# A pipeline of ten attention units in another order, and the residual h added on TensorE instead of GpSimd

## What was changed

Residual: GpSimd's `residual_h` and its vectors go. TensorE adds the high and the low half of h, each multiplied by an identity in fp32r, to the sum in PSUM, 16 matmuls of 128x128 in a step; VectorE adds the bias b2 from a broadcast row. Weights: pieces 12 to 15 are split ahead of the steps, and steps 0 to 3 split two pieces each in place of 4, 3, 3 and 2. Pipeline: unit 9 is computed ahead of step 0's feed-forward part and no longer between its first products; its transposes use the common banks. One pass of elu moves from VectorE to GpSimd, and orders within the queues differ.

```diff
-        STEP_PIECES = (range(12, 16), range(16, 19), range(19, 22), range(22, 24))
         def late_pieces(q):
-            return STEP_PIECES[q] if q < len(STEP_PIECES) else ()
+            return range(min(EARLY + 2 * q, PIECES), min(EARLY + 2 * q + 2, PIECES))
...
@@ gpsimd
+            def elu_low(g):
+                pool.wait_ge(s_eluexp, g + 1)
+                nc.gpsimd.tensor_scalar(elu_t[:, g % 2, :], elu_t[:, g % 2, :], 1.0, -1.0, ALU.min, ALU.add)\
+                    .then_inc(s_elum, 1)
...
-            def residual_h(q, f):
-                pool.wait_ge(q_nT, 2 * q + f + 1)
-                pool.wait_ge(q_agg, 2 * q + 2)
-                affine(graph(q), layer(q), f, g1r, b1r, q_h, 4 * q + 2 * f, normed(q, f))
...
             for q in range(STEPS):
...
-                residual_h(q, 0)
                 inverse_deviation(1, first_half, q_var2, 2 * q + 1, q_rstd2)
...
-                residual_h(q, 1)
...
@@ vector
             def elu(g):
-                nc.vector.tensor_scalar(elu_t[:, h % 2, :], elu_t[:, h % 2, :], 1.0, -1.0, ALU.min, ALU.add)\
-                    .then_inc(s_elum, 1)
...
             def feed_forward_residual(q, f):
                 dve.wait_ge(q_y, 2 * q + f + 1)
-                dve.wait_ge(q_h, 4 * q + 2 * f + 2)
-                nc.vector.tensor_tensor(ps_y[:, f, :], ps_y[:, f, :], x[:, a, rows, :].rearrange("p i n -> p (i n)"),
-                                        ALU.add).then_inc(q_r2, 1)
+                out = ps_y[:, f, :].rearrange("p (i d) -> p i d", i=2)
+                nc.vector.tensor_tensor(out, out, ffb2[:, l:l + 1, :].to_broadcast([P, 2, D]), ALU.add).then_inc(q_r2, 1)
...
             invert(7)
-            keep_first_turned(7)
+            keep_vector_turned(7)
             norm(0)
+            invert(8)
             norm_end(0)
+            elu(6)
+            keep_vector_turned(8)
             gat_first_terms(0)
             first_own_terms(0)
-            invert(8)
-            elu(6)
-            keep_first_turned(8)
             prepare(0)
             elu(7)
             make_mask(3, range(2, NB))
             clear_diagonal(3)
+            masked(9)
+            shifts(9)
             attention_inverse(0)
...
             h_lo_part(0, 1)
-            masked(9)
-            shifts(9)
             invert(9)
-            keep_first_turned(9)
             norm(1)
...
@@ scalar
             bends(0)
+            elu_exp(7)
             exps(0)
-            elu_exp(7)
+            for i in range(NB):
+                keep_xl2(1, i)
             keep_turned(0)
-            keep_xl2(1, 0)
-            keep_xl2(1, 1)
-            keep_h(0, 0)
-            keep_xl2(1, 2)
-            keep_xl2(1, 3)
-            keep_h(0, 1)
             bend(9)
             for i in range(NB):
                 exponent(9, i)
-            for j in range(1, NB):
-                gat_keep_turned(9, j)
+            gat_keep_turned(9, 0)
+            gat_keep_turned(9, 1)
+            keep_h(0, 0)
+            gat_keep_turned(9, 2)
+            gat_keep_turned(9, 3)
+            split_hi(range(12, EARLY))
+            keep_h(0, 1)
...
@@ tensor
+            def add_h(q, i):
+                for k in range(DB):
+                    for h in (h_hi, h_lo):
+                        nc.tensor.matmul(ps_y[:, i // 2, (i % 2) * D + k * P:(i % 2) * D + (k + 1) * P],
+                                         h[:, k, i * P:(i + 1) * P], ident_r[:], start=False, stop=False)
...
+            project_two(1, range(NB))
             turn_weights(0, range(0, 2))
+            row_two(1)
             turn_weights(0, range(2, NB))
             attend(0)
-            project_two(1, range(0, 2))
+            weights_two(1, range(0, 2))
             turn_n(0, 0)
-            project_two(1, range(2, NB))
+            weights_two(1, range(2, NB))
+            attend_two(1)
             turn_n(0, 1)
-            row_two(1)
-            for f in range(2):
-                for c in range(2):
-                    first_product(0, c, (f,))
-            first_product(0, 2)
-            weights_two(1)
-            attend_two(1)
             for q in range(STEPS):
...
                 hi_products(q, 0)
+                add_h(q, 0)
                 hi_products(q, 2, range(0, FB // 4))
+                add_h(q, 2)
                 lo_products(q, 0)
                 hi_products(q, 1)
+                add_h(q, 1)
...
                 hi_products(q, 3)
+                add_h(q, 3)
                 lo_products(q, 3)
```

More of the change, by code:

```diff
@@ L102, in graph_kernel @@
         ident = sb("ident", [P, P])
+        ident_r = sb("ident_r", [P, P], F32R)
         off_diag = sb("off_diag", [P, P], BF16)
@@ L138, in graph_kernel @@
         beta_w = sb("beta_w", [P, L - 1, 2])
-        g1r = sb("g1r", [P, L, D])
-        b1r = sb("b1r", [P, L, D])
+        ffb2 = sb("ffb2", [P, L, D])
         g2r = sb("g2r", [P, L, D])
@@ L186, in graph_kernel @@
         spare = [x[:, a].rearrange("p i d -> p (i d)") for a in range(B)]
-        b2_in = spare[0][:, 0:L * D]
         att2 = spare[1][:, 0:2 * D].rearrange("p (j d) -> p j d", j=2)
@@ L245, in row_of, with turned @@
             return ps_two[:, 0] if k == UNIT_OF_TWO[1] else ps_row[:, k % 2]
-        def turned(k, j):
-            return ps_agg[:, j % 2] if k == UNIT_OF_TWO[1] else gat_ps_turn[:, j % 2]
+        def turned(j):
+            return gat_ps_turn[:, j % 2]
         def ff_bank(c):
@@ L301, in graph_kernel @@
         q_const = sem("q_const")
-        q_b1r = sem("q_b1r")
+        q_ident = sem("q_ident")
         q_beta_w = sem("q_beta_w")
@@ L328, in graph_kernel @@
         q_hlo = sem("q_hlo")
-        q_h = sem("q_h")
         q_ff = sem("q_ff")
@@ L355, in graph_kernel, with vector_tiles @@
         N_CONST = 5
-        SMALL, VECTORS = 4, 6
+        SMALL, VECTORS = 4, 4
+        def vector_tiles(k):
+            return {UNIT_OF_TWO[0]: (0, 2), UNIT_OF_TWO[1]: ()}.get(k, (0,))
         def wait_turned(engine, k, j):
-            if j == 0:
-                engine.wait_ge(s_wtT0, k + 1)
+            by_vector = sum(len(vector_tiles(n)) for n in range(k))
+            if j in vector_tiles(k):
+                engine.wait_ge(s_wtT0, by_vector + vector_tiles(k).index(j) + 1)
             else:
-                engine.wait_ge(s_wtT, (NB - 1) * k + j)
+                engine.wait_ge(s_wtT, NB * k - by_vector + len([n for n in range(j + 1) if n not in vector_tiles(k)]))
         def wait_turned_read(engine, k, j):
@@ L429, in _ @@
                 sp.dma_start(dst[:], t[name]).then_inc(q_small, 16)
-            for dst, name in ((b1r, "beta1"), (g1r, "g1"), (g2r, "g2"), (b2r, "beta2")):
+            for dst, name in ((ffb2, "ff_b2"), (g2r, "g2"), (b2r, "beta2")):
                 broadcast(dst[:].rearrange("p l d -> p (l d)"), t[name].rearrange("l d -> (l d)"), q_const)
-            broadcast(b2_in, t["ff_b2"].rearrange("l d -> (l d)"), q_const)
             load_adj(2, range(2, NB))
@@ L435, in _ @@
             broadcast(att_w.rearrange("p l j d -> p (l j d)"), t["attn_w"][1:L].rearrange("l d -> (l d)"), q_const)
+            load_weights(range(STAGES, STAGES + NB))
             load_adj(3, range(0, 2))
-            load_weights(range(STAGES, 12))
+            load_weights(range(STAGES + NB, EARLY))
             load_adj(3, range(2, NB))
-            load_weights(range(12, PIECES))
+            load_weights(range(EARLY, PIECES))
             for b in range(B):
@@ L489, in inverse_deviation, with affine @@
                     .then_inc(done, 1)
-            def affine(a, l, f, gains, shifts, done, before, data=None):
+            def affine(a, l, f, gains, shifts, done, before):
                 rows = x[:, a, 2 * f:2 * f + 2, :]
-                data = rows if data is None else data
-                nc.gpsimd.tensor_tensor(rows, data, gains[:, l:l + 1, :].to_broadcast([P, 2, D]), ALU.mult)\
+                nc.gpsimd.tensor_tensor(rows, rows, gains[:, l:l + 1, :].to_broadcast([P, 2, D]), ALU.mult)\
                     .then_inc(done, 1)
@@ L513, in _ @@
             normalise(1)
+            elu_low(0)
             pool.wait_ge(s_const, 16 * N_CONST)
@@ L517, in _ @@
             normalise(2)
+            elu_low(1)
             split_lo(range(0, 2))
             normalise(3)
+            elu_low(2)
             split_lo(range(2, 4))
             normalise(4)
+            elu_low(3)
             split_lo(range(4, 6))
             normalise(5)
+            elu_low(4)
             split_lo(range(6, 8))
-            add_bias(1)
+            elu_low(5)
+            split_lo(range(8, 10))
             normalise(6)
@@ L528, in _ @@
             normalise(7)
-            split_lo(range(8, 12))
+            elu_low(6)
+            split_lo(range(10, 12))
+            elu_low(7)
+            add_bias(1)
             inverse_deviation(0, first_half, q_var1, 1, q_rstd1)
             inverse_deviation(0, second_half, q_var1, 2, q_rstd1)
+            split_lo(range(12, EARLY))
```

(124 more changed lines are left out.)

## What the kernel has to compute

```python
# per graph: N = 512 nodes, D = 256
def gat_layer(x, mask, W, a_src, a_dst, bias, concat):       # 4 heads of 128, then 1 of 256
    xl = (x @ W).reshape(B, N, H, F)
    e = leaky_relu(asrc[:, :, None, :] + adst[:, None, :, :], 0.2)
    attn = softmax(where(mask[..., None], e, NEG_INF), axis=1)
    return einsum('bsdh,bshf->bdhf', attn, xl) + bias
h = elu(gat_layer(x, ..., concat=True));  y = gat_layer(h, ..., concat=False)
x = layernorm(x + y)

n = x
for l in range(3):
    scores = leaky_relu(si[:, :, None] + sj[:, None, :] + attn_b[l], 0.2)
    agg = einsum('bij,bjd->bid', softmax(where(mask, scores, -inf)), n)
    h = layernorm(n + agg) * g1[l] + beta1[l]
    ff = gelu(h @ W1[l] + b1[l]) @ W2[l] + b2[l]
    n = layernorm(h + ff) * g2[l] + beta2[l]
out = layernorm(x + n)
```

## Where the time went without the edit

| | us |
|---|---|
| median of three runs | 434.27 (433.14 to 435.0) |
| profiled execution, own time | 431.3 |
| its span on the slowest core | 429.6 |
| TensorE matmul busy | 343.5 (80%) |
| VectorE busy | 259.6 (60%) |
| ScalarE busy | 225.4 (52%) |
| GpSimd busy | 194.5 (45%) |

### Profiler output for the unedited kernel

How to read it: one execution, slowest core, us unless ns; L and a number is a source line. 1 busy time by engine, 2 the same in 40 slices (tenths; PEclk the granted TensorE clock), 3 DMA queues, 4 the chain that set the end, 5 groups by cost and what they waited for, 6 DMA issues and landing times.

```text
span 429.6 us, 5355 instructions; the slowest of 8 cores (425.3 to 429.6 us)
## 1 busy us (share of the span) xinstructions
PE 343.5 (80%) x1760; PEld 268.3 (62%) x1760; DVE 259.6 (60%) x712; ACT 225.4 (52%) x428; POOL 194.5 (45%) x184
## 2 busy tenths in 40 slices
PE   4879997964937698773998899689959898899990
PEld 3333444743715387652897697678858787698880
DVE  0735676674483246177389837772865189758476
ACT  1287799539443606632725870587048806842800
POOL 1024256430215110066039765576558547743972
PEclk9988998996877599987999999699969999999996
DMA  7549702400500100000000000200030000000011
GB/s 235 180 64 348 202 2 98 148 1 1 147 2 0 49 1 2 0 0 2 0 2 1 0 2 1 75 1 2 0 73 2 0 2 0 2 0 3 0 50 49
DMA packets 10571, 18.72 MB, mean 44 GB/s; under 512 B 1840, under 2 KB 3760, under 8 KB 10544
## 3 DMA queue, kind: packets, MB, share of 16 engines
q1 hardware_dynamic: 10544, 18.38, 14.2%
HBM read 17.33 MB, written 1.05 MB: 43 GB/s over the span
## 4 chain that ended last, share of the span: by engine, by line
PE 26%; DVE 23%; issue 21%; POOL 14%; ACT 12%; DMA 2%; DVEq 0%; POOLq 0%; SPq 0%; ACTq 0%
PE ps_c L1355 5%; POOL g_lo L483 4%; PE ps_a L1431 3%; ACT wt_a L1095 3%; POOL rstd_q L488 3%; DVE scrap L697 3%; PE ps_a L1323 3%; POOL x_state L497 2%; POOL x_state L494 2%; DVE h_lo L829 2%; PE ps_d L1333 2%; PE ps_d L1311 2%; DVE stats_q L782 2%; PE ps_b L1377 2%; PE ps_a L1438 2%
## 5 line engine op out<-in xcount | busy, mean ns | idle before, releaser
L483 POOL TENSOR_TENSOR g_lo<-elu_t,g_hi 128x512 fp32r<-128x512 f32 x48 | 62.7, 1326 | 13.5 <-ACT elu_t L1125 12.7
L488 POOL TENSOR_TENSOR rstd_q<-var_q,half 128x2 f32<-128x2 f32 (+1 forms) x27 | 19.3, 715 | 89.7 <-DVE var_q L789 89.5
L1455 PE MATMUL ps_d<-w_hi,g_hi 128*128 128x256 f32 x192 | 48.8, 291 | 5.4 <-ACT g_hi L1125 5.4
L1455 PE MATMUL ps_d<-w_lo,g_hi 128*128 128x256 f32 x192 | 47.3, 283 | 0.0
L1455 PEld LDWEIGHTS ps_d<-w_hi,g_hi 128*128 128x128 f32 x192 | 36.9, 192 | 6.5 <-ACT g_hi L1125 6.3
L1431 PE MATMUL ps_a<-h_hi,w_hi 128*128 128x256 f32 (+1 forms) x96 | 35.1, 372 | 6.9 <-ACT h_hi L1116 6.6
L463 POOL TENSOR_SCALAR wt_bc<-wt_bc,inv 128x512 f32<-128x512 f32 x24 | 16.6, 711 | 48.4 <-DVE inv L646 48.4
L1455 PEld LDWEIGHTS ps_d<-w_lo,g_hi 128*128 128x128 f32 x192 | 36.9, 192 | 0.2
L838 DVE TENSOR_TENSOR ps_d<-ps_d,x_state 128x512 f32<-128x512 f32 x12 | 8.3, 695 | 42.6 <-POOL x_state L497 36.4
L1431 PE MATMUL ps_a<-h_hi,w_lo 128*128 128x256 f32 (+1 forms) x96 | 33.6, 356 | 0.0
L1438 PE MATMUL ps_a<-h_lo,w_hi 128*128 128x256 f32 (+1 forms) x96 | 28.5, 370 | 5.3 <-DVE h_lo L829 5.2
(11 more groups left out here) (158 smaller groups left out, 883.5 us busy)
## 6 DMA issues: line engine op xcount, KB each, us to landing
w_stage<-in_ff_w SPq DMA_DIRECT2D x16, 256.0 KB, 6.6
w_stage<-in_adjT SPq DMA_DIRECT2D x8, 256.0 KB, 8.3
adj_in<-in_adj SPq DMA_DIRECT2D x8, 256.0 KB, 3.1
adj_in<-in_ff_w SPq DMA_DIRECT2D x8, 256.0 KB, 2.9
xT<-in_xT SPq DMA_DIRECT2D x2, 512.0 KB, 5.4
wg<-in_gat_w SPq DMA_DIRECT2D x2, 512.0 KB, 8.9
x<-in_x SPq DMA_DIRECT2D x2, 512.0 KB, 8.5
out<-x SPq DMA_DIRECT2D x4, 256.0 KB, 2.6
```

Source lines behind the costliest of these rows:

```text
L483: nc.gpsimd.tensor_tensor(g_lo[:, c, :], whole[:, c % 2, :], g_hi[:, c, :].bitcast(F32), ALU.subtract).then_inc(q_glo, 1)
L488: nc.gpsimd.tensor_tensor(rstd[:, which, cols], var[:, which, cols], half[:, cols], ALU.pow)\
L1455: nc.tensor.matmul(ps_y[:, i // 2, (i % 2) * D:(i % 2 + 1) * D], g_hi[:, c, i * P:(i + 1) * P], w2(w, layer(q), c), start=(c == 0 and w is ...
```

## On the chip

New time over old: 0.9739, so faster.

The median of four runs is 422.89 us (422.45 to 424.78), against 434.63 us for the kernel before measured beside it: a ratio of 0.9739, 95% interval 0.9695 to 0.9783, so 11.3 us less. Medians are of all runs, and ratios leave out the few in which the cores of one die ran longer at a lower granted clock. The profiled execution took 422.97 us, and the spans of its cores are 413.0 to 421.0 us.

The account below looks back on a forecast made before the run. The prediction took TensorE to bound the feed-forward steps and to wait for graph 1's norm and row terms before them. Minus 9, minus 8, minus 1, plus 8 made 10 us less, 424 us, 8 times in 10 between 413 and 434.

Parts of the forecast that it names:

- The pieces: Feed-forward steps 1 and 2: with two weight pieces a step, 43.4 and 44.0 us fall towards 39.1, about 9 us less.
- The rival: Rival in the experiments, no chance given: the gain comes from GpSimd's freed passes, for which VectorE waited up to 10.1 us.
- The opening: Stretch before the feed-forward steps, 186.5 to 213.6 us: 8 us less from unit 9 and 1 us from other orders.
- unit 9 ahead: Before the steps: with unit 9 before step 0's first products, graph 1's norm and row terms come some 8 us earlier.
- the other orders: The remaining order changes, taken at 1 us less.
- The residual on TensorE: Sixteen narrow matmuls in each of six feed-forward steps: 8 us more, the last step's share fully on the tail.
- 0.15 us each, 1.4 a step: Residual matmuls in each step: eight took 1.18 us, 0.15 each; 0.8 before VectorE's addition plus 0.6 gives 1.4.
- the forecast's rival by which each would cost 0.3: Residual matmuls: 128-column fp32r costs double, 29 us for 96; with unit 9 bringing nothing, near 448 us; slower overall 0.11.

## Looking back

### Why the prediction was right in its total, and where it was not

The main cause of the 11.3 us is the weight pieces, a part of the change that the title does not name. In the kernel before, steps 1 and 2 (of the six feed-forward steps 0 to 5) took a third piece, whose transfer could start only when GpSimd had split the first (267.33 us, with ScalarE's casts of the next h queued behind it until 270.54). Put alone on the kernel before, two pieces a step in place of three gave 423.45 us, a ratio of 0.9775, 9.8 us less; with the old pieces put back into the kernel after it took 428.54 us, 5.7 us more (6.8 by the ratios).

**The pieces, forecast at 9 us less.** Right in mechanism and size: both steps fell from 43.4 and 44.0 to 39.0 us, and 9.8 us were measured. The rival, that GpSimd's freed passes made the gain, fell: with these passes put back in the kernel after it took 416.12 us and kept steps of 39.0 us, and with the passes gone but the old pieces the long steps were there again, 44.1 and 44.7 us.

**The opening, forecast at 8 us less from unit 9 ahead and 1 from the other orders.** The new order of the pipeline alone on the kernel before gave 427.28 us, 5.6 us less by its ratio of 0.987. The mis-sized term is the 8 us for unit 9, the second attention of graph 1, computed ahead of step 0's products. On the mean of the cores its attention starts 7.9 us earlier (175.0 to 167.1), as supposed, but what follows does not come earlier by as much. Its projection now stands ahead of graph 0's attention, which starts 7.9 us later (147.0 to 154.9). Its own matmuls take 8.7 us in place of 7.1, at a granted clock of 0.82. And VectorE has graph 0's last part of h ahead of graph 1's norm and sits idle for 9.2 us, until TensorE, behind unit 9's attention, has made the transpose for it. So graph 1's inverse deviation, the start of the last part of its norm, comes only 3.0 us earlier and the first addition of h 4.4. Of these, 1.7 us were there when the last head ended, against the 1 of the forecast; 2.7 us came between the deviation and the key row (the matmuls that open the next attention), which the forecast did not have: GpSimd stops earlier there, and VectorE's dot products take 0.42 us beside an idle GpSimd in place of 1.24 to 1.51, three of eight slow in place of six. No run changes GpSimd's work there alone, but the three slow ones fewer, at 0.9 us each, make up the 2.7 us.

**The residual on TensorE, forecast at 8 us more.** The whole was near: the kernel after with h back on GpSimd took 416.12 us against 422.89, 6.8 us (5.7 by the ratios). The step "0.15 us each, 1.4 a step" failed. The 0.15 came from dividing the 1.18 us of a group of eight, which holds the last one's own duration; the narrow matmuls stand 0.10 us apart, 1.6 us a step. That also answers the forecast's rival by which each would cost 0.3. Without any h a step takes 38.7 us, with h on GpSimd 39.1, with the matmuls at full clock 39.4. So the exchange costs 0.3 to 0.4 us a step on a core at full clock, not 1.4. The larger part is 1.5 us a step (40.95 less 39.4) in steps 0 to 3 on those cores whose granted clock fell to 0.50 (1.2 of 2.4 GHz) for about 3 us in each step, after TensorE had waited 1.34 us for a gelu and resumed; the slowest core of every timed run has the low mean clock of these cores. Beside the old weight pieces, where every core of the profile runs steps 0 and 3 at full clock, the residual costs little: h on TensorE took 428.54 us and h on GpSimd 427.28. With half of the matmuls moved into that wait, it shrank to 0.41 us, no core of the profile fell, and the kernel took 417.59 us. The Trainium skill (TensorE: Matmul & The Clock Gate, "What's actually happening") describes two clock states, the lower being the default that activity lifts; this case's windows agree as far as they go, with 0.50 and 1.00 as the levels behind an idle stretch. Why cores with the same matmuls and the same wait differ is not shown.

The sum of the singles by ratios, 9.8 and 5.6 less and 5.7 more, is 9.7 us less; the kernel measured 11.3, and the difference is within the interval of a single ratio, about 2 us to either side. That the total came out so near is partly luck. By the ratios the opening gained 3.4 us less than forecast and the residual cost 2.3 us less, and these two errors offset each other; most of what the residual did cost is a loss of clock that the forecast did not have.

### What to carry to other kernels

A stall that shows as waiting for one engine (here 10 us before an addition, put down to GpSimd) may cost little, 0.4 us a step in this case; look for what makes equal steps unequal, here a transfer that starts only once its buffer has been emptied in the same step, and spread such pieces so that each is loaded a step ahead. Here, exchanging GpSimd's work for matmuls on the engine that bounds the step was a loss, 5.7 us, even though GpSimd stood last in the wait; if matmuls must be added, try them where TensorE waits, which won back 4.6 us here. Two parts of one change can hide each other's worth: measure them in all four combinations before one is called cheap.

### What the runs showed of the hardware

VectorE's pass over two SBUF tensors of 128x256 took 0.42 us with GpSimd idle and 1.24 to 1.51 us while GpSimd ran tensor operations back to back; four scalings of 128x256 from SBUF took 1.38 us with GpSimd idle and 5.2 us beside its work. The Trainium skill (SBUF — State Buffer, "SBUF: two separate sides") says that these two engines share a port pair: a VectorE instruction with two SBUF inputs and a GpSimd instruction that reads SBUF take it in turn, and one is blocked for as long as the other runs. The threefold duration of the pass over two tensors agrees with that. So GpSimd's stopping earlier near VectorE's critical stretch fits a gain of 2.7 us here.

The granted clock can differ between cores that run the same instructions with the same wait of 1.34 us, 0.96 against 1.00 and 40.95 against 39.4 us a step, and keep differing over steps 0 to 3. The metric takes the slowest core, so a fall on any one core is paid in full.
